# Slot placement after the ranking, and masks shared with ScalarE, in a four-layer graph kernel

### What is the reference?

```python
edge_index = jnp.stack([src, dst])
h = jnp.maximum(_layernorm(x, axis=-1), 0.0)
x = x + _L0_gnn_ref(h, edge_index, w_i, w_j)      # attention: softmax per target of leaky_relu(s_i[dst] + s_j[src])
h = jnp.maximum(_layernorm(x, axis=-1), 0.0)
x = x + _L1_gnn_ref(h, edge_index)                # neighbours' sum, scaled by both degrees
h = jnp.maximum(_layernorm(x, axis=-1), 0.0)
x = x + _L2_gnn_ref(edge_index, h)                # three rounds of the normalised sum, averaged
h = jnp.maximum(_layernorm(x, axis=-1), 0.0)
x = x + _L3_gnn_ref(h, edge_attr, edge_weight, edge_weight_n2, Wq, Wk, Wv, src, dst)   # 4 heads, per edge
```

### What was edited?

In the grouped pass TensorE places the slots of a part after all four rankings of the following part, where it did so after the second. VectorE no longer makes the marked keys in one go with the keys: it makes their two halves, and the copy of the ranks, between the four adds to `slots`; and the slots of a part are made before those adds. ScalarE waits for the copy of the ranks where it waited for the slots. In the build, ScalarE computes in units 1, 3 and 5 of each seven a steep ramp of the scores, and VectorE takes the minimum of ramp and counts in place of comparing and multiplying; TensorE counts five units ahead, and VectorE makes the one-hot matrices one unit earlier and handles the strip before later.

```diff
-    BY_ACT = ()
+    BY_ACT = (1, 3, 5)
-    LAG = 3
+    LAG = 5
...
                         ahead(r, q, k)
-                        if k == 1 and part_before(i, q, 1):
-                            into_slots(*part_before(i, q, 1))
+                    if part_before(i, q, 1):
+                        into_slots(*part_before(i, q, 1))
...
                         if k == 0 and not (isfirst(i) and q < 2):
-                            act.wait_ge(s_slot, n - 1)
+                            act.wait_ge(s_posw, n - 1)
...
+            def wait_marks(i, q):
+                n = i * NPART + q
                 v.wait_ge(s_key, n + 1)
-                if not (first or second):
+                if not (isinstance(n, int) and n < 2):
                     v.wait_ge(s_placed, n - 1)
-                for r in range(2):
-                    a = nc.vector.tensor_tensor(marked[:, q % 2, r, :, :, :], ohkey0[:, q % 2, :, 0:NBLK, :],
-                                                by_group(lodw[:, r, :], NBLK), ALU.mult)
-                a.then_inc(s_bin, 1)
+            def mark(q, r):
+                return nc.vector.tensor_tensor(marked[:, q % 2, r, :, :, :], ohkey0[:, q % 2, :, 0:NBLK, :],
+                                               by_group(lodw[:, r, :], NBLK), ALU.mult)
+            def place(i, q):
+                nc.vector.tensor_copy(posI[:, bass.ds((i * NPART + q) * PT, PT)], rank[:, q % 2, :]).then_inc(s_posw, 1)
             def slots_of(i, q):
                 v.wait_ge(s_seen, n * PG + PG)
-                nc.vector.tensor_copy(posI[:, bass.ds(n * PT, PT)], rank[:, q % 2, :]).then_inc(s_posw, 1)
...
-            def keep_slots(i, q):
+            def keep_slots(i, q, between):
                     nc.vector.tensor_tensor(here, here, bank[6 + q % 2][:, k * NBLK:k * NBLK + NBLK], ALU.add).then_inc(s_kept, 1)
+                    between(k)
             def sort(i):
                 for q in range(NPART):
-                    if part_after(i, q, 1):
-                        keys_by_tile(*part_after(i, q, 1))
-                    if part_before(i, q, 1):
-                        keep_slots(*part_before(i, q, 1))
+                    new, old = part_after(i, q, 1), part_before(i, q, 1)
+                    if new:
+                        keys_by_tile(*new)
                     slots_of(i, q)
+                    def beside(k):
+                        if new and k < 2:
+                            if k == 0:
+                                wait_marks(*new)
+                            a = mark(new[1], k)
+                            if k == 1:
+                                a.then_inc(s_bin, 1)
+                        if k == 2:
+                            place(i, q)
+                    if old:
+                        keep_slots(*old, beside)
...
                         one_side(w, par, c * AC + u)
-                        if u == 1 and c == 0 and not isfirst(w):
-                            strip_out(w - 1, 1 - par)
-                        if u == 1 and more:
+                        if u == 0 and more:
                             if ncc == 0:
                                 unpack_strip(nw)
                             hot_sources(nw, ncc)
-                        if u == 3 and more:
+                        if u == 2 and more:
                             hot_targets(nw, ncc)
                         if u == 4 and c == 0 and not isfirst(w):
+                            strip_out(w - 1, 1 - par)
+                        if u == 6 and c == 0 and not isfirst(w):
                             strip_in(w - 1, 1 - par, i if par else i - 1)
```

More of the change, by code:

```diff
@@ L1682, in keep_slots @@
                     nc.vector.tensor_tensor(here, here, bank[6 + q % 2][:, k * NBLK:k * NBLK + NBLK], ALU.add).then_inc(s_kept, 1)
+                    between(k)
             def sort(i):
                 for q in range(NPART):
-                    if part_after(i, q, 1):
-                        keys_by_tile(*part_after(i, q, 1))
-                    if part_before(i, q, 1):
-                        keep_slots(*part_before(i, q, 1))
+                    new, old = part_after(i, q, 1), part_before(i, q, 1)
+                    if new:
+                        keys_by_tile(*new)
                     slots_of(i, q)
+                    def beside(k):
[9 more added lines that the diff above has]
+                        keep_slots(*old, beside)
+                    else:
+                        for k in range(PG):
+                            beside(k)
             keys_by_tile(0, 0)
+            wait_marks(0, 0)
+            mark(0, 0)
+            mark(0, 1).then_inc(s_bin, 1)
             turns(v, ITERS, sort, last=1)
-            keep_slots(ITERS - 1, NPART - 1)
+            keep_slots(ITERS - 1, NPART - 1, lambda k: None)
             v.wait_ge(s_kept, NPP * PG)
```

### What did one profiled run look like?

How to read it: one execution, slowest core, us unless ns; L and a number is a source line. 1 busy time by engine, 2 the same in 40 slices (tenths; PEclk the granted TensorE clock), 3 DMA queues, 4 the chain that set the end, 5 groups by cost and what they waited for, 6 DMA issues and landing times.

```text
span 14784.1 us, 346590 instructions
## 1 busy us (share of the span) xinstructions
PE 10870.6 (74%) x110544; PEld 9587.7 (65%) x110545; DVE 8901.2 (60%) x17797; ACT 4565.7 (31%) x15049; POOL 7950.2 (54%) x7913
## 2 busy tenths in 40 slices
PE   5266666688888886799677676785777777777775
PEld 5255555566666665788655555664777777777775
DVE  9777777799999999899811111003444444444443
ACT  0155555555555554799600000001111111111111
POOL 0143434344444444688855555102777777777774
PEclk8699889999999998999899999996565555565555
DMA  9711111143434333211399999993222222222225
GB/s 354 95 31 31 31 31 31 32 141 136 138 137 138 137 133 119 47 32 32 81 386 387 371 387 377 392 406 112 76 76 75 76 76 76 76 76 76 76 76 53
DMA packets 2067650, 2072.94 MB, mean 140 GB/s; under 512 B 1358023, under 2 KB 1599305, under 8 KB 2057164
## 3 DMA queue, kind: packets, MB, share of 16 engines
q1 hardware_dynamic: 1494492, 759.83, 19.2%
q10 hardware_dynamic: 359536, 973.13, 17.2%
q0 software_dynamic: 212992, 332.69, 9.0%
HBM read 1453.81 MB, written 610.89 MB: 140 GB/s over the span
## 4 chain that ended last, share of the span: by engine, by line
DVE 21%; DMA 20%; issue 19%; PE 18%; POOL 13%; SPq 4%; DVEq 3%; ACT 2%; ACTq 1%; POOLq 0%
DMA area<-countfile 15%; POOL area L909 13%; DVE area L1742 5%; DVE area L1930 3%; PE bank L987 3%; PE bank L1175 2%; PE bank L1120 2%; DMA area<-fileA 2%; PE bank L1077 2%; PE bank L960 2%; PE bank L1158 2%; DMA area<-table,area 2%; ACT area L1219 2%; DVE area L1669 2%; DVE area L1726 2%
## 5 line engine op out<-in xcount | busy, mean ns | idle before, releaser
L790 POOL DMA_INDIRECT fileA<-area,posS x3328 | 4049.6, 1217 | 1279.1 <-issue 934.3
L909 POOL DMA_INDIRECT area<-table,area x3328 | 3380.1, 1016 | 1959.3 <-DMA area<-fileA 991.1
L1120 PE MATMUL bank<-area 128*128 128x128 f16 x28812 | 1969.6, 221 | 787.1 <-DMA area<-countfile 694.7
L1120 PEld LDWEIGHTS bank<-area 128*128 128x128 f16 x28812 | 1625.7, 98 | 1131.1 <-DMA area<-countfile 1058.3
L1175 PE MATMUL bank<-area 128*128 x6656 | 1526.5, 424 | 1111.8 <-DVE area L2087 1108.5
L1175 PEld LDWEIGHTS bank<-area 128*128 128x128 f32 x6656 | 1450.4, 330 | 1176.1 <-issue 1176.1
L1039 PE MATMUL bank<-area 128*128 128x261 f16 x9604 | 1959.7, 282 | 173.3 <-DVE area L1742 171.2
L784 POOL COPY posS<-area 128x8 int32 x416 | 148.3, 357 | 3480.3 <-DMA area<-fileB 3480.0
L1253 ACT ACTIVATE area<-bank 128x512 f16<-128x512 f32 (+1 forms) x2450 | 1441.7, 588 | 1221.2 <-PE bank L1023 1218.7
L1041 PE MATMUL bank<-area 128*128 128x131 f16 x9604 | 1811.2, 225 | 3.3 <-issue 3.1
L1742 DVE SCALAR_TENSOR_TENSOR area<-area,nsj 128x512 f16<-128x512 f32 (+1 forms) x2450 | 1665.2, 736 | 44.1 <-ACT area L1253 41.3
(11 more groups left out here) (287 smaller groups left out, 17823.4 us busy)
## 6 DMA issues: line engine op xcount, KB each, us to landing
area<-countfile ACTq DMA_DIRECT2D x2058, 448.0 KB
countfile<-area SPq DMA_DIRECT2D x686, 448.0 KB
fileA<-area SPq DMA_DIRECT2D x64, 1742.0 KB, 40.8
area<-fileA SPq DMA_DIRECT2D x416, 268.0 KB
area<-in_edge_attr SPq DMA_DIRECT2D x1664, 64.0 KB
fileA<-area,posS POOLq DMA_INDIRECT x3328
area<-table,area POOLq DMA_INDIRECT x3328
recB<-fileB SPq DMA_DIRECT2D x1664, 7.0 KB
```

The source lines that it names most:

```text
L790: pool.indirect_dma_start(fileA, bass.IndirectOffsetOnAxis(ap=posS[:, r, t:t + 1], axis=0), rowA[:, r, t, :], None).then_inc(s_scA[r], 16)
L909: pool.indirect_dma_start(gat[:, q, t, :], None, table[LAST], bass.IndirectOffsetOnAxis(ap=rec[:, q, t, A_IDX:A_IDX + 1].bitcast(I32), axi ...
L1120: mm = nc.tensor.matmul(bank[2 * par + h][:, 0:XW], cring[:, k % RINGC, j, h * P:h * P + P], X2[p % 2][:, a, :, :].rearrange("p k f -> p ( ...
```

### How fast was the old version?

| | |
|---|---|
| time, median of 3 runs | 14746.53 us (14740.11 to 14748.55) |
| profiled execution, own time | 14785.84 us |
| span of its profile | 14784.1 us |
| busy: TensorE (PE) | 10870.6 us, 74% |
| busy: VectorE (DVE) | 8901.2 us, 60% |
| busy: GpSimd (POOL) | 7950.2 us, 54% |
| busy: ScalarE (ACT) | 4565.7 us, 31% |
| chain that ended last, by engine | DVE 21%, DMA 20%, issue 19%, PE 18%, POOL 13% |

### Did it help?

Run time went down by 3.6%.

The kernel after takes 14213.28 us (median of 4 runs, 14202.62 to 14216.49), the kernel before 14747.12 us (4 runs, 14740.11 to 14748.55): 534 us less, ratio 0.9638, 95% interval 0.9621 to 0.9654. The profiled execution of after took 14211.62 us.

A forecast was written before the change was run, and what follows sets the result against it. VectorE was taken to bound both the grouped pass and the build, with later stages unchanged: 14,747 - 250 - 260 = about 14,235 us, range 14,070 to 14,450 us 8 times in 10, chance 0.93 faster.

The forecast's parts named there:

- 250 us and 260 us: Forecast gains: 250 us in the grouped pass (0.6 us for each of 416 parts), 260 us in the build after waits.
- its reason for the pass: Grouped pass: VectorE's one instruction stream sets the pace; only its waits go, with marks and copy between the adds.
- 340 us of VectorE's work: Build: in 1,050 of 2,450 units a compare becomes a 16-bit minimum, 0.32 us saved each, 340 us in all.
- The price of the mask: Build: a 747 ns compare becomes a 16-bit minimum of 512 elements, estimated at 0.42 us.
- The loss to waits: Build: some of the 340 us is lost to waits between VectorE, TensorE and ScalarE, leaving 260 us.
- The strongest way to the other side: Build ramps hide nothing, 630 us against 340 saved, nothing won in the pass: about 15,035 us; chance of slower 0.03.
- the 0.6 us assumed: Build: length of one ScalarE ramp; three per seven units make 1.8 us, against 3.6 us of ScalarE's idle time.
- the adds' waits for each other: Grouped pass: each add's wait for the add before, 58.0 us or 0.46 us a part, goes.
- the marks' wait for TensorE: Grouped pass: the marked keys' wait for TensorE's placement, 19.6 us or 0.16 us a part, goes.
- the register load stays: Grouped pass: VectorE's idle time for loading registers, 64.8 us or 0.52 us a part, is unchanged.
- slack enough to follow: Grouped pass: reading of the ranks can keep up with VectorE's faster stream; no size given.

### Why was the prediction right?

The forecast was 14,235 us, the measurement 14,213 us. Of the 534 us won, 216 us came from the grouped pass, where the order of the work on VectorE and TensorE was changed, and 318 us from the build, where 1,050 of 2,450 masks became 0.33 us cheaper and the way through the other engines became short enough for that to show. The forecast had 250 us and 260 us: 34 us too much and 58 us too little. That its sum is off by only 22 us is in part luck, since the two errors have opposite signs, and its reason for the pass fell.

**The main cause in the build: a cheaper mask, which only pays because the round trip was shortened with it.** The forecast took 340 us of VectorE's work away (1,050 masks at 0.32 us each), lost some of it to waits between engines, and put 260 us down. By the traces the build became 321 us shorter. The price of the mask was right: 747 ns before, 426 ns after. The loss to waits was mis-sized: some 20 us in place of 80. What the forecast didn't see is that the shared masks need the earlier counts and one-hot matrices. With the masks alone the kernel took 14806 us beside 14794 us before, because seven units then are a round trip (targets' one-hot, count, copy, count, ramp, copy, mask, sources, masks, targets) of 7.62 us, as long as VectorE's work had been: it waited for ScalarE's copy for 0.93 us of them. With the earlier counts and one-hot matrices alone it took 14779 us, because VectorE's work was the limit at 7.57 us. With all of the change seven units take 6.59 us, and VectorE is again the limit. With the masks and the counts five units ahead it won 117 us, with the masks and the earlier one-hot matrices 214 us, and with all three 318 us (the whole change less the pass alone). The forecast named the whole gain from the mask; the right sum came out because the diff held both halves.

The compare has a 32-bit operand, the minimum only 16-bit ones. The Trainium skill (VectorE: DVE Perf Modes, "What auto-detection actually checks") says that VectorE takes two elements a cycle where every tensor is 16-bit with step 1, and that a two-tensor operation can have this mode. The trace agrees, also for bf16 and f16 mixed: one minimum after another instruction costs 0.33 to 0.34 us of the timeline, a compare 0.66 to 0.67 us. The two also differ in kind, as the compare does two operations in one instruction, and no run here changes the type alone.

**The strongest way to the other side** was that each ramp stands ahead of a count's copy and that nothing of it hides, 630 us. It was the right place to look: with the masks alone the ramp lies in the round trip and eats the gain, though the kernel was then only 12 us slower than before. In the kernel after it hides: ScalarE's wait for TensorE shrank (425.9 us to 145 us in 1,000 us of the build), and VectorE's wait for ScalarE's copies grew only from 13 to 28 us there. A ramp takes 722 ns and not the 0.6 us assumed.

**The grouped pass** was forecast at 250 us, 0.6 us for each of 416 parts, and gave 216 us when it was changed alone. The forecast took the waits in VectorE's own stream for what goes: the adds' waits for each other (0.46 us a part) and the marks' wait for TensorE (0.16 us a part). Both went, to zero in the trace. The step that failed is "the register load stays": the idle time before the first add, while four registers are loaded, went from 0.52 to 0.81 us a part, because two marks no longer ran beside it. That is 0.29 us a part, 120 us over 416 parts. Another 49.2 us of idle time in 2,000 us, 0.13 us a part, is new where the loop turns. What made up for these losses was not in the forecast either. In the same 700 us VectorE's idle time went from 1.45 us to 1.21 us a part (181.6 us over 125 parts, 167.5 us over 138), but its busy time fell too, from 4.15 to 3.86 us, with the same instructions: put between one another, a mark or an add starts before the one ahead of it has ended (an add runs from 1507.14 to 1507.40 us, and the mark behind it starts at 1507.35 us). So the size came out nearly right by errors that cancel.

And the reason given, that the interleaving of marks and adds wins the time, fell. With the marks ahead of the adds again, but the slots and the placement in their new order, the kernel took 14206 us beside 14794 us before (ratio 0.9605, against 0.9638 for the whole change): the adds waited for each other again for 0.44 us a part, but the load now hid under slots and marks (0.08 us a part), and the pass took 2047 us for 2110 us. What wins in the pass is the order; the interleaving costs about as much as it saves, or somewhat more.

The traces show why the order mattered. Before, TensorE waited 1.53 us a part for the slots, placed them, and only then ranked the rest of the following part, whose ranks the next slots need. This way round was as long as VectorE's stream: the last ranks were read 0.09 us (median) before VectorE used them. From that I estimate that VectorE alone, with the placement left where it was, could have won about 0.2 us a part of the 0.52 us: these 0.09 us, and 0.11 us for the copy that no longer stands ahead of the slots. The forecast said without a working that the reading of the ranks has slack enough to follow. It has in the kernel after, where TensorE waits for the slots no longer and the ranks are ready 1.44 us ahead; before it had next to none. No run moved the placement by itself, so how the gain divides between it and VectorE's new order stays open.

### What carries over to other kernels?

An engine that is busy for 97% of a stage can stand in front of a round trip of nearly the same length (7.62 us, with the ramps in it, against 7.57 us of work here); so can one that is idle for a quarter of it, as in the pass. Before its work is made cheaper, add up the loop of semaphores through the other engines, and shorten that loop in the same change, since either half alone may measure as nothing. Filling waits by interleaving helps only if what is moved wasn't itself covering something: look at what ran beside a register load before taking it away. Two halves of a change that gain nothing when tried alone are not to be dropped before they are tried together.

### What did the runs show of the hardware?

- The load of four registers by VectorE's sequencer takes 0.965 us (median of 416). The adds behind it start only after it has ended, while instructions ahead of it run beside it: with the slots alone ahead, 0.81 us a part was left idle, and with the slots and both marks ahead 0.08 us. In the kernel with the marks ahead a load began at 1504.1 us, before the two marks ahead of it had started (1504.42 us). The Trainium skill (DMA: Bandwidth & Descriptors, "Latency and other measured facts") gives a floor of about 600 ns for such a load; the trace has 965 ns for four registers.
- ScalarE's ramp from memory, 512 elements to bf16, takes 722 ns, and its copy of 512 counts out of PSUM with a sum takes 584 ns beside it; the forecast had put the ramp at about 0.6 us.
- GpSimd's scatters became slower in the build, where no other engine waited for them: the issue of one went from 1457 to 1900 ns in the mean (1,000 us of the build). The cause wasn't looked for.
